# Paired attention over three shared PSUM banks, with its loops written out and keys and values shared in one layer

**Profile.** One profiled execution on the slowest core, in us unless ns is written; L12 is line 12 of the kernel. 1 busy time (PEld: TensorE's weight loads), 2 busy tenths in 40 slices (PEclk: granted clock), 3 DMA queues, 4 the chain that ended last, 5 costly groups with the idle time before them and its releaser, 6 DMA issues. The chain is left out here.

```text
span 4631.6 us, 94470 instructions
## 1 busy us (share of the span) xinstructions
PE 4135.4 (89%) x31130; PEld 2724.9 (59%) x31130; DVE 2718.7 (59%) x9169; ACT 2653.5 (57%) x5899; POOL 284.6 (6%) x328
## 2 busy tenths in 40 slices
PE   6989989887965699997999999999759999999997
PEld 4555655655743466764666666666536566666665
DVE  5656666654444311114766767677687767677666
ACT  1767777782341133334766757677327757577674
POOL 1111111110031000000000000000120000000000
PEclk7999999998987799998999999999879999999998
DMA  2000000001000000000000000000000000000000
GB/s 71 2 2 2 2 2 2 2 2 47 1 1 0 1 1 0 0 0 22 6 8 7 6 7 8 6 7 6 1 4 8 6 7 7 5 8 6 6 7 19
DMA packets 22140, 35.10 MB, mean 8 GB/s; under 512 B 4313, under 2 KB 18530, under 8 KB 21218
## 3 DMA queue, kind: packets, MB, share of 16 engines
q1 hardware_dynamic: 21730, 29.94, 2.1%
HBM read 27.84 MB, written 2.10 MB: 6 GB/s over the span
## 5 line engine op out<-in xcount | busy, mean ns | idle before, releaser
L580 ACT COPY pT_L<-ps_t 128x512 f32<-128x512 f32 (+1 forms) x1280 | 644.0, 546 | 670.3 <-PE ps_t L379 663.3
L572 ACT ACTIVATE sc_L<-sc_L,low_L 128x128 f32<-128x128 f32 (+7 forms) x1024 | 796.5, 780 | 25.9 <-DVE low_L L479 21.8
L379 PE MATMUL ps_t<-ident,sc_L 128*128 128x128 f32 x4608 | 661.5, 280 | 31.2 <-DVE sc_L L489 21.5
L379 PEld LDWEIGHTS ps_t<-ident,sc_L 128*128 128x128 f32 x4608 | 509.5, 141 | 283.7 <-issue 184.4
L368 PE MATMUL ps_s<-kT_L,qT_L 64*128 64x512 f32 (+3 forms) x3072 | 647.0, 523 | 2.5 <-issue 1.7
L394 PE MATMUL ps_o<-pT_L,vv_L 128*64 128x256 f32 (+1 forms) x5120 | 554.5, 363 | 5.0 <-DVE oT_L L493 5.0
L489 DVE TENSOR_SCALAR sc_L<-sc_L,rinv_L 128x128 f32<-128x128 f32 (+7 forms) x1024 | 486.1, 517 | 18.3
L394 PEld LDWEIGHTS ps_o<-pT_L,vv_L 128*64 128x64 f32 x5120 | 347.9, 137 | 235.2 <-issue 63.6
L1168 PEld LDWEIGHTS ps_o<-f_w,hid_F 128*128 128x128 f32 x3328 | 393.2, 192 | 64.7 <-issue 59.3
L368 PEld LDWEIGHTS ps_s<-kT_L,qT_L 64*128 64x128 f32 x3072 | 249.7, 186 | 300.5 <-issue 174.4
L473 DVE TENSOR_SCALAR_CACHE_REDUCE sc_L<-ps_s 128x512 f32<-128x512 f32 x512 | 332.4, 687 | 146.2 <-PE ps_s L368 146.1
(11 more groups left out here) (330 smaller groups left out, 5283.5 us busy)
## 6 DMA issues: line engine op xcount, KB each, us to landing
wbuf_L<-in_wqkv SPq DMA_DIRECT2D x64, 192.0 KB, 2.3
f_w<-in_f_w SPq DMA_DIRECT2D x2, 2304.0 KB, 10.7
f_w<-in_f_w SPq DMA_DIRECT2D x2, 1024.0 KB, 7.1
out_x<-x SPq DMA_DIRECT2D x4, 512.0 KB, 3.2
wmod<-in_wmod SPq DMA_DIRECT2D x1, 1536.0 KB, 6.7
w_out<-in_w_out SPq DMA_DIRECT2D x2, 512.0 KB, 4.4
cos<-in_cos SPq DMA_DIRECT2D x1, 512.0 KB, 5.2
sin<-in_sin SPq DMA_DIRECT2D x1, 512.0 KB, 6.3
```

The costliest lines, as they stand in the source:

```text
L379: mm = nc.tensor.transpose(TURNED[c % 2][:, (q * H + h) * P:(q * H + h + 1) * P], t.sc[:, i % SLOTS, h, (k + q) * P:(k + q + 1) * P], t.id ...
L572: nc.scalar.activation(t.sc[:, i % SLOTS, h, 0:w], t.sc[:, i % SLOTS, h, 0:w], ACT.Exp, bias=t.low[:, r:r + 1], scale=-1.0, accum_out=t.rs ...
L580: nc.scalar.copy(t.pT[:, i // 2 % 2, k * H:(k + m) * H, (i % 2) * P:(i % 2 + 1) * P], TURNED[c % 2][:, 0:m * H * P].rearrange("p (j c) -> ...
```

**Timings so far.**

| | before |
|---|---|
| median of 3 runs | 4636.08 us (4635.05 to 4640.13) |
| profiled execution's own time | 4633.44 us |
| span of its trace | 4631.6 us |
| TensorE matmul (PE) busy | 4135.4 us, 89% |
| TensorE weight load (PEld) busy | 2724.9 us, 59% |
| VectorE (DVE) busy | 2718.7 us, 59% |
| ScalarE (ACT) busy | 2653.5 us, 57% |

**Task.**

```python
# layer 2: 16 heads of 64, causal, each with its own keys and values
score = einsum('bihd,bjhd->bijh', q, k) / 64 ** 0.5
out = einsum('bijh,bjhd->bihd', softmax(masked(score)), v) @ W_out
# layer 3: 16 query heads, 4 heads of keys and values, each repeated for 4 query heads
k = repeat(k, 4, axis=1); v = repeat(v, 4, axis=1)
out = softmax(q @ k.T * 64 ** -0.5 + causal) @ v @ Wo.T
# around each, with layer norm and gates per batch
h = layernorm(x) * (1 + ca) + sa
x = x + ga * attention(h)
```

**Change tried.** The loops over batches of the attentions of layers 0, 2 and 3, and those over groups in layers 2 and 3, are written out, so that semaphore counts and addresses are constants. `paired_attention` takes `shared`: with 2 (layer 3) two neighbouring groups use one set of keys and values, and an odd group makes only its two q units, in the steps 3 and 6; with 1 (layer 2) all six units are made. Turns, units and norm transposes no longer have banks of their own: in the order in which TensorE issues them (`RING`) they go around three banks, and each waits until the one three before it was copied or read. The order of the work on each engine is otherwise kept. The diff, cut to its core:

```diff
-def paired_attention(nc, t, layer, groups, w_dram):
+def paired_attention(nc, t, layer, groups, w_dram, shared):
 ...
-    UNITS = [("k", 0), ("q", 0), ("v", 0), ("k", 1), ("q", 1), ("v", 1)]
-    NU = len(UNITS)
-    UNIT_AT = {s: s - 2 for s in range(2, NT)}
 ...
+    UNIT_AT = {("k", 0): 2, ("q", 0): 3, ("v", 0): 4, ("k", 1): 5, ("q", 1): 6, ("v", 1): 7}
+    UNITS_OF = [[unit for unit in UNIT_AT if n % shared == 0 or unit[0] == "q"] for n in range(B * groups)]
+    ORDER = [(n, kind, c) for n in range(B * groups) for kind, c in UNITS_OF[n]]
+    MADE = {u: k + 1 for k, u in enumerate(ORDER)}
+    KQ_READ = {u: k + 1 for k, u in enumerate([u for u in ORDER if u[1] != "v"])}
+    RING = []
+    for n in range(B * groups):
+        for s in range(NT):
+            tr = [(n, "turn", c) for c in range(len(turns)) if turns[c][0] == s]
+            if n % groups == groups - 1 and s < NCH and n + 1 < B * groups:
+                norm = [(n, "norm", s)]
+            else:
+                norm = []
+            units = [u for u in ORDER if u[0] == n + 1 and UNIT_AT[u[1:]] == s]
+            RING += tr[0:2] + norm + units + tr[2:4]
+    PLACE = {entry: k for k, entry in enumerate(RING)}
+    V_READ = {u: k + 1 for k, u in enumerate([u for u in ORDER if u[1] == "v"])}
 ...
-        TURNED, VALUES, MISC = t.ps_t, t.ps_o[0], t.ps_o[1]
-        EV0, O0, CP0, PV0, SC0 = 4, 1, 2, 2, 1
-
-        def await_unit_read(pe, n, u):
-            kinds = [kind for kind, _ in UNITS[:u + 1]]
-            if kinds[u] == "v":
-                pe.wait_ge(t.v_read, n * kinds_total[1] + kinds.count("v"))
+        BANKS, VALUES = (t.ps_t[0], t.ps_t[1], t.ps_o[1]), t.ps_o[0]
+        EV0, O0, PV0, SC0 = 4, 1, 2, 1
+
+        def await_unit_read(pe, u):
+            if u[1] == "v":
+                pe.wait_ge(t.v_read, V_READ[u])
             else:
-                pe.wait_ge(t.kq_read, n * kinds_total[0] + u + 1 - kinds.count("v"))
-
-        kinds_total = (4, 2)
-
-        def unit_bank(u):
-            return SCORES[u // 2 % 2][u % 2]
+                pe.wait_ge(t.kq_read, KQ_READ[u])
+
+        def units_at(n, s):
+            return [(n, kind, c) for kind, c in UNITS_OF[n] if UNIT_AT[kind, c] == s]
+
+        def last_unit(n):
+            return (n,) + UNITS_OF[n][-1]
+
+        def first_units():
+            return [((0,) + u, SCORES[k // 2 % 2][k % 2]) for k, u in enumerate(UNITS_OF[0])]
+
+        def bank_of(entry):
+            return BANKS[PLACE[entry] % 3]
+
+        def await_bank(pe, entry):
+
+            k = PLACE[entry]
+            now = entry[0] - (0 if entry[1] in ("turn", "norm") else 1)
+            if PLACE[entry] % 3 == 2 and now % groups == 0 and now:
+                pe.wait_ge(t.scaled_done, now // groups * NT + SC0)
+            if k >= 3:
+                n, kind, c = RING[k - 3]
+                if kind == "turn":
+                    pe.wait_ge(t.copied, n * NTC + c + 1)
+                elif kind == "norm":
+                    pe.wait_ge(t.hT_ready, (n // groups + 1) * NCH + c + 1)
+                else:
+                    await_unit_read(pe, (n, kind, c))
+
+        def kv_side(n):
+            return n // shared % 2
 
         def half(h):
             return slice(h * D, (h + 1) * D)
 
         def over_batches(start, group, finish, eng):
-            def batch(b, next_b):
-                n = b * groups
-                group(n, 0, 0, True, False, None)
-                group(n + 1, 1, 1, False, False, None)
-                with eng.Fori(1, groups // 2 - 1) as pair:
-                    for side in (0, 1):
-                        group(n + (pair * 2 + side), pair * 2 + side, side, False, False, None)
-                group(n + (groups - 2), groups - 2, 0, False, False, next_b)
-                group(n + (groups - 1), groups - 1, 1, False, True, next_b)
+            start()
+            for b in range(B):
+                next_b = b + 1 if b + 1 < B else None
+                for g in range(groups):
+                    group(b * groups + g, g, g % 2, g == 0, g == groups - 1, next_b if g >= groups - 2 else None)
                 finish(b, next_b)
 ...
-                with sp.Fori(0, B) as b:
-                    with sp.Fori(0, groups) as g:
-                        sp.wait_ge(t.unit_done, (b * groups + g) * NU + 1)
-                        sp.dma_start(t.wbuf[:, :], w_dram[ds(g, 1), :, :].rearrange("a p n -> (a p) n"))\
-                            .then_inc(t.w_here, 16)
+                for n in range(B * groups):
+                    sp.wait_ge(t.unit_done, (MADE[last_unit(n - 1)] if n else 0) + 1)
+                    sp.dma_start(t.wbuf[:, :], w_dram[n % groups, :, :]).then_inc(t.w_here, 16)
 ...
-                def unit_ahead(n, u, next_b):
-                    if u == 0:
+                def unit_ahead(u, next_b):
+                    n, kind, c = u
+                    if (kind, c) == UNITS_OF[n][0]:
                         pe.wait_ge(t.w_here, n * 16 + 16)
                         if next_b is not None:
                             pe.wait_ge(t.hT_ready, next_b * NCH + NCH)
-                        await_unit_read(pe, n - 1, NU - 1)
-                    else:
-                        await_unit_read(pe, n, u - 1)
-                    unit(n, u, MISC)
+                    await_bank(pe, u)
+                    unit(u, bank_of(u))
 
                 def scores(n, c, side):
                     i, k0, k1 = chunks[c]
-                    if i == 0:
-                        await_unit_read(pe, n, 1)
-                    elif i == 4 and k0 == 0:
-                        await_unit_read(pe, n, 4)
+                    if i in (0, 4) and k0 == 0:
+                        await_unit_read(pe, (n, "q", i // 4))
                     pe.wait_ge(t.ev_done, n * (2 * NQ) + (2 * c - 2 + EV0))
                     for h in range(H):
                         mm = nc.tensor.matmul(SCORES[c % 2][h][:, 0:k1 - k0], t.qT[half(h), side, i * P:(i + 1) * P],
-                                              t.kT[half(h), side, k0:k1], start=True, stop=True)
+                                              t.kT[half(h), kv_side(n), k0:k1], start=True, stop=True)
                     mm.then_inc(t.qk_done, 1)
 
                 def turn(n, c):
                     i, k, m = turns[c]
                     if c == turns_of[i][0]:
                         pe.wait_ge(t.norm_done, n * (NT * H) + H * (i + 1))
-                    pe.wait_ge(t.copied, n * NTC + (c - 1 + CP0))
+                    await_bank(pe, (n, "turn", c))
                     for q in range(m):
                         for h in range(H):
-                            mm = nc.tensor.transpose(TURNED[c % 2][:, (q * H + h) * P:(q * H + h + 1) * P],
+                            mm = nc.tensor.transpose(bank_of((n, "turn", c))[:, (q * H + h) * P:(q * H + h + 1) * P],
                                                      t.sc[:, i % SLOTS, h, (k + q) * P:(k + q + 1) * P], t.ident[:, :])
                     mm.then_inc(t.tr_done, 1)
 
-                def values(n, j, side):
+                def values(n, j):
                     K = 2 * j + 2
-                    pe.wait_ge(t.copied, n * NTC + (turns_of[2 * j + 1][-1] + 1 + CP0))
-                    if j == 0:
-                        await_unit_read(pe, n, 2)
-                    elif j == 2:
-                        await_unit_read(pe, n, 5)
+                    pe.wait_ge(t.copied, n * NTC + turns_of[2 * j + 1][-1] + 1)
+                    if j in (0, 2):
+                        await_unit_read(pe, (n - n % shared, "v", j // 2))
                     pe.wait_ge(t.o_done, n * PAIRS + (j + O0))
                     for k in range(K):
                         q0 = 0 if k < K - 1 else P
                         for h in range(H):
-                            mm = nc.tensor.matmul(VALUES[half(h), q0:2 * P], t.vv[:, side, k, half(h)],
+                            mm = nc.tensor.matmul(VALUES[half(h), q0:2 * P], t.vv[:, kv_side(n), k, half(h)],
                                                   t.pT[:, j % 2, k * H + h, q0:2 * P], start=(k == 0), stop=(k == K - 1))
                     mm.then_inc(t.pv_done, 1)
 
                 def norm_ahead(n, b, c):
-                    if c:
-                        pe.wait_ge(t.hT_ready, b * NCH + c)
-                    else:
-                        await_unit_read(pe, n, NU - 1)
+                    await_bank(pe, (n, "norm", c))
                     pe.wait_ge(t.ln_xn, b * NT + 4 * (c + 1))
                     for j in range(4):
-                        mm = nc.tensor.transpose(MISC[:, j * P:(j + 1) * P], t.xn[:, 4 * c + j, :], t.ident[:, :])
+                        mm = nc.tensor.transpose(bank_of((n, "norm", c))[:, j * P:(j + 1) * P], t.xn[:, 4 * c + j, :], t.ident[:, :])
                     mm.then_inc(t.ln_tr, 1)
 ...
                         for c in tr[0:2]:
                             turn(n, c)
-                        if first and s == 2:
```

(83 more changed lines are left out.)

**Forecast.** TensorE, busy 292 of 300 us, was taken to bound layers 2 and 3. The terms, 59 + 23 - 65 + 10 - 12 = +15 us, meant slightly slower: 4648 us predicted, within 4595 to 4690.

**Effect.** The kernel needs nearly the same time, 0.23% less.

The changed kernel takes 4622.59 us (median; 4619.94 to 4628.58), the kernel before 4635.06 us in the same series: a ratio of 0.9977, with a 95% interval of 0.997 to 0.9984. It is faster by 12.5 us, where 4648 us had been forecast. The profiled execution took 4622.39 us, its span is 4620.5 us.

What follows compares the result with a forecast made beforehand.

Steps and rivals of the forecast that it cites:

- the ring's 82: Layers 2 and 3: TensorE's new waits for the reads of q1, 59 us, and of v0, 23 us.
- What bounds: Layers 2 and 3: TensorE bounds, 292 of 300 us busy; work removed shortens the time, each new wait lengthens it.
- The ring, q1: Step 7, first turn: TensorE idles 0.95 us for ScalarE's q1 read in each of 62 groups, 59 us.
- The ring, v0: Step 5, second turn: waits for v0's read; less k1's 0.26 us, 0.5 us in 46 groups, 23 us.
- The ring, the copies: Turns in layers 2 and 3: the sum held no term for waits for copies that the third bank removes.
- Sharing: Layer 3, sixteen odd groups without k and v units: 4.05 us each, 65 us saved; VectorE may keep 10.
- The loops, the step that failed: Batch edges, six in layers 2 and 3, three in layer 0: each saves a 1.56 us issue gap, about 12 us.

**Why the prediction was wrong: the written-out loops gave 42.5 us, not 12.**

The change is three changes, and two of them nearly cancel. Added one after another, they gave: loops written out alone, 4634.7 to 4592.2 us (-42.5); the ring of three banks on top, to 4674.2 us (+82.0); sharing on top of both, to 4622.6 us (-51.6). The sum is -12 us. The forecast was -12, +82 (59 for q1 and 23 for v0) and -55 (65 less 10), which is +15.

That the ring's 82 was met owes to this order. The forecast had counted v0's wait in the 46 groups that still make v units when layer 3 shares, and sharing against the banks of before. In that order the loops gave -42.5, sharing -36.3 (4592.2 to 4555.9) and the ring +66.7 (to 4622.6): sharing was taken 19 us too high and the ring 15 us too dear. That these two errors nearly cancel in the sum is luck; some 15 us of both are the same waits for copies, which neither term held.

- **What bounds.** It was said that TensorE bounds layers 2 and 3, so that work taken from it shortens the time and each new wait lengthens it. That held: in 300 us of layer 3 it was busy for 292 us before and 280 after, and layer 2, from which no work was taken, grew by 30.0 us.
- **The ring, q1.** It was said that in step 7 the first turn would wait 0.95 us for ScalarE's read of q1 (queries, second half of the tokens) in every group made ahead, 59 us in all. (The row of that read ends at 3712.20 and not at 3712.15, which makes it 1.00 us.) The trace shows 1.07 us each time and 65.9 us in the two layers. That this is the cost, and not slack, was shown by moving that read alone ahead of two copies and an exponential: the waits vanished and the kernel took 4559.1 us instead of 4622.6.
- **The ring, v0.** A wait of 0.75 us for VectorE's read of v0 (values, first half) ahead of the second turn of step 5 was forecast, and 0.70 us came, 32.5 us in the 46 groups. The k1 unit had waited for the same reads, 16.9 us in 62 groups or some 12.5 us in these, so that 20 us are new, against 23.
- **The ring, the copies.** The forecast put at nothing what the third bank gives back: with sharing and the banks of before, turns wait 17.5 us for copies in the two layers, and with the ring they do not.
- **Sharing.** 55 us were forecast, and it gave 36.3 us with the banks of before and 51.6 us with the ring. With the banks of before TensorE's busy time in layer 3 fell by 52.2 us (1110.0 to 1057.8), where 61 had been counted for 64 units, and its idle time grew by 15.4 us: groups that make no k and v units issue their turns closer together, and with two banks these wait for copies, 16.0 us in layer 3 against 1.5 us where every unit is made. With the ring, busy time fell by 57.5 us; waits for VectorE's scaled rows rose from 5.7 to 23.1 us, so VectorE kept 17 us and not 10, and the v0 waits of the odd groups, 11.5 us, went.
- **The loops, the step that failed.** The gain of the written-out loops was sized by one idle gap of TensorE, 1.56 us, times nine edges: 12 us. The loops alone gave 42.5 us: 21.8 us until layer 2 begins, 11.0 us in layer 2 and 10.1 us in layer 3. Nine edges were too many, since a loop over three batches jumps back twice: layer 2 shows two such gaps. But an edge costs far more than its gap. In layers 2 and 3 nearly all of the gain lies in the two batches that the loop enters by a jump back, 4.5 to 5.7 us each; the inner loops, and counts held in registers, cost nothing that shows (the first batch of a layer, which has both, differs by 0.5 us at most, the last by 0.2). Of an edge, 3.2 to 3.3 us are idle time of TensorE: the gap, and behind it a longer wait for VectorE ahead of the second turn, 1.74 us against 0.35. The other 1.4 to 2.5 us are the clock: behind this idle time the granted clock fell to half (1.2 of 2.4 GHz) for 3.4 or 6.8 us, and a unit of two records took 1.81 us instead of 1.02; with the loops written out it did not fall at these edges. In layer 0, by a mark in every half group (a matmul for q), the lead of the changed kernel grows by 5.1 and 4.7 us over the two jumps back, behind which the clock was at half for 10.2 us before and is for 3.4 us now. It grows by 1.3 us over the loop's end and by another 10 us within the three batches that ran in the loop's body, and stays at 21.4 us all through the last batch, which stood behind the loop as straight code. What makes the body of layer 0's loop slower away from its edges was not settled: the clock is at half there for two stretches of 3.4 us in either kernel, and no run separates register arithmetic from the rest.

With 42.5 in place of 12, the same sum ends at about -15 us, next to the -12.5 measured, with the luck said above. The Trainium skill, in "Runtime: NRT & Kernel Launch", section "Instruction fetch mechanics", says that a taken branch to a place outside the window already fetched breaks the sequential prefetch, and that the engine stalls for the fetch. In layers 2 and 3 the traces agree with that rule: about 5 us for each jump back, next to nothing at the loops' other batches, and four or five packets of the instruction queues within 10 us around each jump back, where the loop's end has one. That it is the fetch that TensorE waits for was argued and not shown; the traces name only an "issue" gap and a longer wait for VectorE.

The main cause of the small outcome is thus that the ring takes back, by waits of TensorE for the reads of q1 and v0, what sharing gives: with the banks of before put back, and all else as changed, the kernel takes 4555.9 us, 66.7 us less than the changed one. That the outcome is still faster, and not slower by the 15 us of the sum, is due to the written-out loops, which alone gave 42.5 us.

**What to carry to other kernels.**

When buffers of their own become one ring, list for each entry which reader frees its place, and when that reader gets to it in its own order: a bank freed by the last instruction of a step holds up a turn that no longer has anything to do with it. Moving that one read earlier was worth 63.5 us here, five times what the whole change gave. Size a loop's edge by comparing an iteration entered by a jump with one that is not, from mark to mark, and not by one idle gap of the engine that bounds; read the granted clock behind the gap as well.

**What the runs showed of the hardware.**

A jump back at the end of a long loop body cost 4.5 to 5.7 us in each of layers 2 and 3. The engine that bounds was idle for 3.2 to 3.3 us more there, 1.56 us of it in one gap at the edge looked at, and then ran at half its clock (granted 0.50, 1.2 GHz) for 3.4 or 6.8 us, which cost another 1.4 to 2.5 us. Leaving the loop cost 0.2 to 0.3 us. Short inner loops of two passes cost nothing that can be seen. Long straight code had no price that shows: with 32 groups written out in a row, every batch between the first and the last took 282.0 us.
